# Window attention of a four-layer kernel: values of two windows by one matmul, keys spread from PSUM, bias and loads in a new order

## The chip, the cores and the metric

The kernel runs on the eight cores of one Trainium2 chip. All cores run the same program, each on its own data, and none waits for another. The metric is the device time in microseconds of the slowest core.

## What is computed

The input x has 4 images of 32 channels and 64 x 64 pixels. Four residual layers follow one another, each on the group-normalised x (32 groups, so one group is one channel):

```python
x = x + _L0_conv_ref(_gn(x), ...)   # shifted 8x8 window attention, 4 heads of 8
x = x + _L1_conv_ref(_gn(x), ...)   # quantised 3x3 convolution
x = x + _L2_conv_ref(_gn(x), ...)   # up, leaky ReLU, down
x = x + _L3_conv_ref(_gn(x), ...)   # deformable 3x3 convolution, group norm, ReLU
```

The change touches the first one only:

```python
x = jnp.roll(x, (-SHIFT, -SHIFT), axis=(2, 3))
qkv = jnp.einsum('bchw,oc->bohw', x, qkv_w)
...
attn = jnp.einsum('wnqd,wnkd->wnqk', q, k) * SCALE
attn = attn + bias[None]
attn = attn.reshape(B, nW, NH, N, N) + mask[None, :, None]
attn = jax.nn.softmax(attn, axis=-1).reshape(B * nW, NH, N, N)
out = jnp.einsum('wnqk,wnkd->wnqd', attn, v)
...
out = jnp.einsum('bchw,oc->bohw', out, proj_w) + proj_b[None, :, None, None]
out = jnp.roll(out, (SHIFT, SHIFT), axis=(2, 3))
```

A window is 8 x 8 pixels, 64 tokens. The mask adds -100 between tokens of different zones in the windows of the last row and column.

## The kernel before, in words

Each core has one image; the two cores of an image differ only in which channels of the last layer they produce. The 128 partitions are four quarters of the image's rows (16 rows each) times 32 channels. Of the first layer (attention_layer) a core has 16 pieces: 2 rows of windows (NROW, r) times 8 windows along a row (NW, w) for all four quarters at once. These 16 are the steps n = 8r + w.

The input comes twice: x (unshifted, for the residual) and xw (shifted and cut into windows, one half per row r). Both hold the same values on every partition up to the shift. At the start VectorE takes the statistics of x (L388). From an identity matrix it builds "channel" and "quarter" (L391 to L395), two constants with which one matmul gathers the statistics of a channel over the four quarters (place_stats L146, Norm.tensor L162, aggregate L167, root on ScalarE L181, then L169 and L171). ScalarE normalises xw into R (L495), in two pieces of four windows for row 0 and one for row 1. TensorE projects R to keys and queries (project, L604).

The scores of a step are two matmuls (p = 0, 1), each with a stationary operand LQ and a moving operand RK of 128 partitions (L653). One half of the partitions of LQ holds the queries of two quarters, masked so that only one quarter is seen (ScalarE, copy_queries L514); the other half holds an identity (set_identity, L312). The matching halves of RK hold the keys, spread into four head blocks with zeros elsewhere (L413 on VectorE, L352 on GpSimd, L506 on ScalarE), and the relative position bias (set_bias L307 and L487 for row 0; a DMA that repeats the bias eight times, L332, for row 1). In the last windows a further matmul adds the zone mask (L656) from zones and zone_keys, which VectorE converts to bf16 (L410, L411).

A step then has: maximum (VectorE, L426), subtract (L431), exponential (ScalarE, L526), sum of an earlier step (L436), its reciprocal (L441), the scaling (GpSimd, L357), four transposes (TensorE, L666), their copy (ScalarE, L531), and the values (TensorE, L676). At the end come the output projection (L692), the addition to x (L446) and the statistics for the next layer (L450, L146).

The orders are written out by hand for each engine, and every engine works through its list in order:

- VectorE: for each n maximum(n), total(n-2), subtract(n), invert(n-2); at steps 4 and 5 of row 0 also one key spread of row 1. Ahead of step 0 it makes ten key spreads of row 0: four for windows 0 to 3 on the lower half of the partitions, two on the upper half, and four for windows 4 to 7 on the lower half. All read Ks, which ScalarE copies out of PSUM (copy_keys, L502).
- ScalarE: copies out of PSUM, exponentials, and in row 0 what prepare_row lists: at step 0 the normalisation of row 1, at 1 the value copies of row 0, at 2 to 5 queries and keys of row 1.
- TensorE: transposes(n-3), values(n-5), scores(n+2). scores(n) waits until subtract(n-2) has freed its PSUM bank. The values are projected by project_v (L617): for each window two matmuls of R (64 tokens as stationary operand) with two variants of wv, into the two halves of the partitions. Each variant has zeros for every other head of a pair, so that the result, copied in one piece to Vm (copy_values, L520), is block-shaped for L676. Row 0's come after scores 1 and in step 0, row 1's in quarters at steps 6, 7, 8 and 9.
- keep_warm (L187) issues matmuls whose result nobody reads.
- SP issues all loads in one queue: x in two halves, ident, biasr, xw, wq, wk, masks, wv, zones, zone_keys, wp, wpn, the bias of row 1, then the weights of the later layers ("loads"), for which GpSimd waits at the end of the first layer.

A float32 matmul shows as two records in the trace, a transpose as one.

## Time and profile before

| | us |
|---|---|
| median of 3 runs | 185.09 (184.32 to 185.58) |
| profiled execution | 184.44 |
| its span, slowest core (core 0) | 182.7 |
| its span, fastest core (core 3) | 179.8 |
| TensorE matmul busy, core 0 | 161.2 (88%) |
| VectorE busy | 136.2 (75%) |
| ScalarE busy | 83.2 (46%) |
| GpSimd busy | 47.7 (26%) |

The span runs from the first to the last instruction of a core; the profiled execution's own time is 1.7 us longer. PE is TensorE's matmuls, PEld its weight loads, DVE VectorE, ACT ScalarE, POOL GpSimd, SPq the sequencer that issues DMAs. Times in the rows are us from the start of the span. The busy shares are means over four layers with different limits; where the first layer waits can only be read from its own stretch of the timeline.

### The profile page before, as it was taken

How to read it: one execution, taken by the hardware profiler on the slowest of the kernel's cores; microseconds unless marked ns; L12 is line 12 of the kernel's file. 1: busy time of each engine (PE TensorE's matmuls, PEld its weight loads, DVE VectorE, ACT ScalarE, POOL GpSimd, SP SyncE). 2: the span in 40 equal slices, each digit the busy share in tenths (PEclk: the TensorE clock that was granted, in tenths of full speed). 3: DMA queues.
4: the chain of work that ended last, by engine and by line, in shares of the span. 5: the costliest groups of instructions: out<-in, count | busy, mean ns of one | idle time of the engine just before them, and what ended most of it. 6: DMA issues, size and time to landing. Idle time of an engine off the chain costs nothing. (4 is left out here: it accounts for less than half of the span.)

```text
span 182.7 us, 3783 instructions; the slowest of 8 cores (179.8 to 182.7 us)
## 1 busy us (share of the span) xinstructions
PE 161.2 (88%) x1509; PEld 103.2 (56%) x1509; DVE 136.2 (75%) x270; ACT 83.2 (46%) x172; POOL 47.7 (26%) x52
## 2 busy tenths in 40 slices
PE   0588996999999886999989999999998899999950
PEld 0465773666675872632677777777878432222430
DVE  1789899966995588354877666666567699999783
ACT  3469679866665355331404733333303447134101
POOL 2227065644456008000000000000002102669700
PEclk9999999999999999699999999999999999999996
DMA  4999500000000000000000000000000100000001
GB/s 136 219 237 188 154 0 2 4 2 4 0 0 4 0 0 4 4 0 0 5 0 0 4 0 0 4 0 0 4 0 4 25 7 4 0 0 4 2 0 57
DMA packets 4678, 4.91 MB, mean 27 GB/s; under 512 B 908, under 2 KB 4078, under 8 KB 4660
## 3 DMA queue, kind: packets, MB, share of 16 engines
q1 hardware_dynamic: 4660, 4.66, 10.9%
q8 instruction: 12, 0.20, 0.4%
q14 instruction: 6, 0.05, 0.1%
HBM read 4.27 MB, written 0.26 MB: 25 GB/s over the span
## 5 line engine op out<-in xcount | busy, mean ns | idle before, releaser
L653 PE MATMUL S<-RK,LQ 128*128 128x256 f32 x64 | 19.4, 430 | 2.3 <-DVE D L431 1.2
L1050 ACT ACTIVATE z<-b,bias 92x138 f32<-92x138 f32 x48 | 13.5, 371 | 17.5 <-PE b L1079 17.5
L357 POOL TENSOR_TENSOR E<-E,inv 128x512 f32<-128x512 f32 x15 | 15.7, 1051 | 19.1 <-DVE inv L441 19.1
L1186 POOL TENSOR_SCALAR pad<-x,rstd,shift 32x64 f32<-32x64 f32 x3 | 1.7, 576 | 68.1 <-DVE shift L171 67.9
L918 PE MATMUL acc<-xs,w1s 96*32 96x256 f32 (+1 forms) x216 | 16.6, 467 | 0.3 <-DVE xs L807 0.3
L1004 DVE SCALAR_TENSOR_TENSOR z<-z 92x276 f32<-92x276 f32 x24 | 10.6, 442 | 7.6 <-ACT z L1050 6.3
L653 PEld LDWEIGHTS S<-RK,LQ 128*128 128x128 f32 x64 | 11.9, 207 | 7.1 <-issue 5.7
L1090 PEld LDWEIGHTS b<-db,z 92*74 92x74 f32 x192 | 14.0, 147 | 1.5 <-issue 0.4
L1090 PE MATMUL b<-db,z 92*74 92x64 f32 (+1 forms) x192 | 14.0, 233 | 0.0
L426 DVE TENSOR_REDUCE mx<-S 128x8 f32<-128x512 f32 x16 | 10.9, 681 | 3.7 <-PE S L656 2.8
L1079 PE MATMUL b<-t1s,ub 128*92 128x276 f32 x48 | 13.1, 408 | 0.1
L918 PEld LDWEIGHTS acc<-xs,w1s 96*32 96x32 f32 x216 | 6.8, 115 | 10.2 <-issue 6.4
L531 ACT ACTIVATE PT<-T 128x512 f32<-128x512 f32 x16 | 9.5, 595 | 5.2 <-PE O L676 4.4
L526 ACT ACTIVATE E<-D 128x512 f32<-128x512 f32 x16 | 10.0, 628 | 3.3 <-DVE D L431 3.2
L431 DVE TENSOR_TENSOR D<-S,mx 128x512 f32<-128x512 f32 x16 | 10.9, 680 | 0.1
L436 DVE TENSOR_REDUCE den<-E 128x8 f32<-128x512 f32 x16 | 10.7, 669 | 0.0
L666 PE MATMUL T<-ident,E 128*128 128x128 f32 x64 | 10.1, 280 | 0.3 <-POOL E L357 0.3
L187 PE MATMUL b<-ident 128*128 128x128 f32 x78 | 10.3, 280 | 0.0
L187 PE MATMUL S<-ident 128*128 128x128 f32 x24 | 4.6, 348 | 6.0 <-DMA ident<-in_ident 6.0
L187 PEld LDWEIGHTS b<-ident 128*128 128x128 f32 x78 | 9.3, 192 | 0.9 <-issue 0.8
L1193 POOL TENSOR_TENSOR part_down<-part_down,part_cols 128x512 f32<-128x512 f32 x2 | 6.5, 3233 | 11.7 <-ACT part_down L1357 11.7
L899 ACT ACTIVATE tg<-acc,magic 128x256 f32<-128x256 f32 (+1 forms) x9 | 4.9, 545 | 9.8 <-PE acc L918 9.8
(210 smaller groups left out, 327.2 us busy)
## 6 DMA issues: line engine op xcount, KB each, us to landing
RK<-in_biasr SPq DMA_DIRECT2D x2, 512.0 KB, 8.8
x<-in_x SPq DMA_DIRECT2D x2, 256.0 KB, 3.2
xw<-in_xw SPq DMA_DIRECT2D x1, 512.0 KB, 6.6
pick<-in_pick SPq DMA_DIRECT2D x1, 256.0 KB
out<-y SPq DMA_DIRECT2D x2, 128.0 KB, 1.8
w3p<-in_w3p SPq DMA_DIRECT2D x1, 192.0 KB
w3m<-in_w3m SPq DMA_DIRECT2D x1, 192.0 KB
ub<-in_ub SPq DMA_DIRECT2D x1, 138.0 KB
```

What stands on the lines that cost most here:

```text
L187: nc.tensor.matmul(bank[:, 0:P], operand, operand, start=True, stop=True)
L357: nc.gpsimd.tensor_tensor(per_group(E[i % NW]), per_group(E[i % NW]), spread_out(inv[i % 2]), ALU.mult)\
L426: nc.vector.tensor_reduce(mx[i % 2][:, :], per_group(S[i % 2]), AX_X, ALU.max).then_inc(s["mx_ready"], 1)
L431: nc.vector.tensor_tensor(per_group(D[i % 2]), per_group(S[i % 2]), spread_out(mx[i % 2]), ALU.subtract)\
L436: nc.vector.tensor_reduce(den[i % 2][:, :], per_group(E[i % NW]), AX_X, ALU.add).then_inc(s["den_ready"], 1)
L653: last = nc.tensor.matmul(bank, LQ[r][p][:, w, :, :].rearrange("p b q -> p (b q)"), RK[r][p][:, w, :], start=True, stop=mask is None)
L666: last = nc.tensor.transpose(T[i % 2][:, g, :], E[i % NW][:, P * g:P * g + P], ident[:, :])
L918: last = nc.tensor.matmul(acc[half][g][C * b:C * b + C, columns], wts[:, 3 * g + row, :], xs[:, b, rows.start + row:rows.stop + row, :].re ...
L1004: nc.vector.scalar_tensor_tensor(zk, zk, SLOPE, zk, ALU.mult, ALU.max).then_inc(s["z_ready"], 1)
L1050: nc.scalar.activation(z[c % 2][k][:, a, :], Y[k][0:JB, UPLEN * a:UPLEN * (a + 1)], ACT.Identity, bias=bias[:, k, 2 * c + a:2 * c + a + 1] ...
L1079: nc.tensor.matmul(Y[k][0:JB, 0:2 * UPLEN], ub[:, JB * k:JB * k + JB], t1[c % 2][:, :, :].rearrange("p a i -> p (a i)"), start=True, stop= ...
L1090: last = nc.tensor.matmul(G[c % 2][0:HALF, first + BANDS[k].start:first + BANDS[k].stop], z[c % 2][k][:, a, W * t:W * t + HALF], db[:, k, ...
```

## The change

- wq and wk are one load (wqk). The constants "channel" and "quarter", the query masks (already scaled) and the head masks come by one load (consts). Nothing is built from the identity on VectorE any more.
- The loads are ordered: xw of row 0, consts, xw of row 1, ident, wqk, the bias of row 0 windows 0 to 3 (two transfers), wv, zones, zone_keys, the bias of row 0 windows 4 to 7, wp, wpn, the bias of row 1 (four transfers), x, the later weights. set_bias is gone: all bias blocks come by DMA.
- The first statistics are taken from xw, which holds the same values as x.
- keep_warm at the start has ten matmuls on a zeroed tile warm_in instead of one on ident.
- VectorE spreads the lower half of the keys straight from PSUM as soon as the projection is done. Those of windows 4 to 7, and the two zone conversions, come after step 1. ScalarE copies only the half of the keys that others read.
- All four identity blocks are made by GpSimd, two before the key spreads and two after. GpSimd also zeroes Vm at the start.
- project_v makes the values of two windows by one matmul, four per row, with one wv. ScalarE copies them in four pieces per row, each 64 x 4 x 4 x 8 elements, into the zeroed blocks of Vm. Row 0's matmuls come after scores 1, row 1's all at step 6; row 1's copies are at steps 7 and 8.

```diff
-        wq, wk = mem.sb("wq", [P, P]), mem.sb("wk", [P, P])
-        wv, wp, wpn = (mem.sb(n, [P, 2, P]) for n in ("wv", "wp", "wpn"))
-        masks = mem.sb("masks", [P, 2 + NH])
-        qmask = mem.sb("qmask", [P, 2])
-        biasr = mem.sb("biasr", [P, NH * TOK])
+        wqk = mem.sb("wqk", [P, 2 * P])
+        wq, wk = wqk[:, 0:P], wqk[:, P:2 * P]
+        wv = mem.sb("wv", [P, P])
+        wp, wpn = (mem.sb(n, [P, 2, P]) for n in ("wp", "wpn"))
+        qmask, head_mask = keep["qmask"], keep["head_mask"]
...
+        VALUE_PIECES = [(odd, i) for odd in range(2) for i in range(2)]
...
-        def value_banks(r):
-            return O if r == 0 else (A, Bk)
+        def value_bank(r):
+            return O[0] if r == 0 else A
...
-        def set_bias(copy, u, p, done):
-            o = TOK * (1 - p)
-            copy(RK[u][p][o:o + TOK, :, :],
-                 biasr[o:o + TOK, :].rearrange("p (o k) -> p o k", o=1).broadcast_to([TOK, NW, NH * TOK])).then_inc(done, 1)
...
-            for i in range(NCH):
-                rows = slice(ROWS * i, ROWS * (i + 1))
-                sp.dma_start(x[:, rows, :], d["x"][:, rows, :]).then_inc(x_part[i], 16)
+            sp.dma_start(xw[:, 0, :], d["xw"][:, 0, :]).then_inc(xw_part[0], 16)
+            sp.dma_start(keep["consts"][:, :], d["consts"]).then_inc(s["consts_loaded"], 16)
+            sp.dma_start(xw[:, 1, :], d["xw"][:, 1, :]).then_inc(xw_part[1], 16)
             sp.dma_start(ident[:, :], d["ident"]).then_inc(s["id_loaded"], 16)
-            sp.dma_start(biasr[:, :], d["biasr"]).then_inc(s["bias_loaded"], 16)
-            sp.dma_start(xw[:, :, :], d["xw"]).then_inc(s["xw_loaded"], 16)
-            for dst, name in ((wq, "wq"), (wk, "wk"), (masks, "masks")):
-                sp.dma_start(dst[:, :], d[name]).then_inc(s["w_loaded"], 16)
-            sp.dma_start(wv[:, :, :], d["wv"]).then_inc(s["v_loaded"], 16)
+            sp.dma_start(wqk[:, :], d["wqk"]).then_inc(s["w_loaded"], 16)
+            def move_bias(r, i):
+                for p in range(2):
+                    o, windows = TOK * (1 - p), PARTS[0][i]
+                    sp.dma_start(RK[r][p][o:o + TOK, windows.start:windows.stop, :], d["biasr"][o:o + TOK, :].rearrange("p (o k) -> p o k", o=1)
+                                 .broadcast_to([TOK, len(windows), NH * TOK])).then_inc(bias_moved[r][i], 16)
+            move_bias(0, 0)
+            sp.dma_start(wv[:, :], d["wv"]).then_inc(s["v_loaded"], 16)
             sp.dma_start(zones_in[:, :], d["zones"]).then_inc(s["zones_loaded"], 16)
             sp.dma_start(zone_keys_in[:, :, :], d["zone_keys"]).then_inc(s["zones_loaded"], 16)
+            move_bias(0, 1)
             for dst, name in ((wp, "wp"), (wpn, "wpn")):
-                sp.dma_start(dst[:, :, :], d[name]).then_inc(s["v_loaded"], 16)
-            for p in range(2):
-                o = TOK * (1 - p)
-                sp.dma_start(RK[1][p][o:o + TOK, :, :], d["biasr"][o:o + TOK, :].rearrange("p (o k) -> p o k", o=1)
-                             .broadcast_to([TOK, NW, NH * TOK])).then_inc(s["bias_moved"], 16)
+                sp.dma_start(dst[:, :, :], d[name]).then_inc(s["wp_loaded"], 16)
+            for i in range(2):
+                move_bias(1, i)
+            sp.dma_start(x[:, :, :], d["x"]).then_inc(x_loaded, 16)
...
+            for r in range(NROW):
+                nc.gpsimd.memset(Vm[r][:, :, :], 0.0).then_inc(s["v_zero"], 1)
+            pool.wait_ge(s["v_zero"], NROW)
+            pool.wait_ge(s["consts_loaded"], 16)
             pool.wait_ge(s["id_loaded"], 16)
             pool.wait_ge(s["zones_zero"], 2)
-            set_identity(nc.gpsimd.tensor_copy, 1, 0, s["eye_pool"])
-            pool.wait_ge(s["eye_pool"], 1)
+            for p in range(2):
+                set_identity(nc.gpsimd.tensor_copy, 0, p, s["eye_pool"])
+            pool.wait_ge(s["eye_pool"], 2)
...
+            nc.vector.memset(warm_in[:, :], 0.0).then_inc(s["warm_set"], 1)
             nc.vector.memset(one[:, 0:1], 1.0).then_inc(s["one_set"], 1)
             nc.vector.memset(keep["eps"][:, :], EPS).then_inc(s["one_set"], 1)
-            for i in range(NCH):
-                dve.wait_ge(x_part[i], 16)
-                nc.vector.bn_stats(stats[:, i, :], x[:, ROWS * i:ROWS * i + ROWS, :].rearrange("p y x -> p (y x)"))\
-                    .then_inc(s["bn0"], 1)
-            dve.wait_ge(s["id_loaded"], 16)
-            nc.vector.tensor_reduce(keep["per_channel"][:, :], ident[:, :].rearrange("p (q c) -> p c q", q=NQ), AX_X, ALU.add).then_inc(s["summed"], 1)
-            nc.vector.tensor_reduce(keep["quarter"][:, :], ident[:, :].rearrange("p (q c) -> p q c", q=NQ), AX_X, ALU.add)\
-                .then_inc(s["channel_ready"], 1)
-            dve.wait_ge(s["summed"], 1)
-            nc.vector.tensor_copy(keep["channel"][:, :].rearrange("p (q c) -> p q c", q=NQ),
-                                  keep["per_channel"][:, :].rearrange("p (o c) -> p o c", o=1).broadcast_to([P, NQ, C])).then_inc(s["channel_ready"], 1)
-            dve.wait_ge(s["channel_ready"], 2)
-            dve.wait_ge(s["bn0"], NCH)
+            for r in range(NROW):
+                dve.wait_ge(xw_part[r], 16)
+                nc.vector.bn_stats(stats[:, r, :], xw[:, r, :]).then_inc(s["bn0"], 1)
+            dve.wait_ge(s["consts_loaded"], 16)
+            dve.wait_ge(s["bn0"], NROW)
             place_stats(nc, keep, 0).then_inc(keep["placed_stats"], 1)
-            dve.wait_ge(s["bias_loaded"], 16)
-            set_bias(nc.vector.tensor_copy, 0, 1, s["bias_dve"])
             norm.vector(nc, dve, A)
-            for p in range(2):
-                set_identity(nc.vector.tensor_copy, 0, p, s["eye_dve"])
-            dve.wait_ge(s["w_loaded"], 16 * 3)
-            nc.vector.tensor_scalar(qmask[:, :], masks[:, 0:2], SCALE, None, ALU.mult).then_inc(s["qmask_ready"], 1)
-            dve.wait_ge(s["zones_zero"], 2)
-            dve.wait_ge(s["zones_loaded"], 32)
-            nc.vector.tensor_copy(zones[0:NZONE, :], zones_in[:, :]).then_inc(s["zones_ready"], 1)
-            nc.vector.tensor_copy(zone_keys[0:NZONE, :, :], zone_keys_in[:, :, :]).then_inc(s["zones_ready"], 1)
-            def spread(r, part, windows, h):
+            def spread(r, source, part, windows, h):
                 nc.vector.tensor_scalar(RK[r][part.start // TOK][part, windows.start:windows.stop, TOK * h:TOK * h + TOK],
-                                        Ks[part, TOK * windows.start:TOK * windows.stop].rearrange("p (w q) -> p w q", q=TOK),
-                                        masks[part, 2 + h:3 + h], None, ALU.mult).then_inc(s["k_spread"], 1)
-            for i, p, heads in ((0, 0, range(NH)), (0, 1, [h for h in range(NH) if h not in POOL_HEADS[0]]), (1, 0, range(NH))):
-                dve.wait_ge(s["k_copied"], i + 1)
-                part, windows = slice(TOK * p, TOK * p + TOK), PARTS[0][i]
+                                        source[part, TOK * windows.start:TOK * windows.stop].rearrange("p (w q) -> p w q", q=TOK),
+                                        head_mask[part, h:h + 1], None, ALU.mult).then_inc(s["k_spread"], 1)
+            def spread_part(i, p, heads):
+                if p == 0:
+                    dve.wait_ge(s["k_done"], i + 1)
+                else:
+                    dve.wait_ge(s["k_copied"], i + 1)
                 for h in heads:
-                    spread(0, part, windows, h)
+                    spread(0, Ks if p else KEY_BANKS[i], slice(TOK * p, TOK * p + TOK), PARTS[0][i], h)
+            spread_part(0, 0, range(NH))
+            spread_part(0, 1, [h for h in range(NH) if h not in POOL_HEADS[0]])
...
+                    if n == 1:
+                        spread_part(1, 0, range(NH))
+                        dve.wait_ge(s["zones_zero"], 2)
+                        dve.wait_ge(s["zones_loaded"], 32)
+                        nc.vector.tensor_copy(zones[0:NZONE, :], zones_in[:, :]).then_inc(s["zones_ready"], 1)
+                        nc.vector.tensor_copy(zone_keys[0:NZONE, :, :], zone_keys_in[:, :, :]).then_inc(s["zones_ready"], 1)
                     if r == 0 and w in VECTOR_SPREAD_AT:
                         dve.wait_ge(s["k_copied"], 3)
-                        spread(1, slice(0, TOK), PARTS[1][0], VECTOR_SPREAD_AT[w])
+                        spread(1, KEY_BANKS[2], slice(0, TOK), PARTS[1][0], VECTOR_SPREAD_AT[w])
...
+            dve.wait_ge(x_loaded, 16)
...
-            act.wait_ge(s["bias_loaded"], 16)
-            set_bias(copy, 0, 0, s["bias_act"])
...
-                nc.scalar.activation(Ks[:, cols], KEY_BANKS[i][:, cols], ACT.Copy).then_inc(s["k_copied"], 1)
+                part = slice(0, TOK) if i == 2 else slice(TOK, P)
+                nc.scalar.activation(Ks[part, cols], KEY_BANKS[i][part, cols], ACT.Copy).then_inc(s["k_copied"], 1)
...
-            def copy_values(r, half):
-                act.wait_ge(s["v_done"], 2 * r + half + 1)
-                nc.scalar.activation(Vm[r][:, 4 * half:4 * half + 4, :].rearrange("p w c -> p (w c)"), value_banks(r)[half][:, :], ACT.Copy)\
-                    .then_inc(s["v_copied"], 1)
+            def copy_values(r, pairs):
+                act.wait_ge(s["v_zero"], NROW)
+                act.wait_ge(s["v_done"], r + 1)
+                for odd, i in pairs:
+                    dst = Vm[r][TOK * i:TOK * i + TOK, odd:NW:2, :].rearrange("p w (c i d) -> p w c i d", i=2, d=HD)[:, :, :, i, :]
+                    src = value_bank(r)[TOK * odd:TOK * odd + TOK, :].rearrange("p (w c i d) -> p w c i d", w=NW // 2, i=2, d=HD)[:, :, :, i, :]
+                    nc.scalar.activation(dst, src, ACT.Copy).then_inc(s["v_copied"], 1)
...
-                    if n in (NW, NW + 2):
-                        copy_values(1, n // (NW + 1))
+                    if n in (NW - 1, NW):
+                        copy_values(1, VALUE_PIECES[2 * (n - NW + 1):2 * (n - NW + 2)])
...
-            pe.wait_ge(s["id_loaded"], 16)
-            keep_warm(nc, S[0], ident[:, :], 1)
-            pe.wait_ge(s["channel_ready"], 2)
+            pe.wait_ge(s["warm_set"], 1)
+            keep_warm(nc, S[0], warm_in[:, :], 10)
+            pe.wait_ge(s["consts_loaded"], 16)
             pe.wait_ge(keep["placed_stats"], 1)
             norm.tensor(nc, A)
-            keep_warm(nc, S[0], ident[:, :], 4)
-            pe.wait_ge(s["w_loaded"], 16 * 3)
+            keep_warm(nc, S[0], warm_in[:, :], 4)
+            pe.wait_ge(s["id_loaded"], 16)
+            pe.wait_ge(s["w_loaded"], 16)
...
-            def project_v(r, half, windows=range(0, NW // 2)):
-                if half == 0 and r > 0:
+            def project_v(r):
+                if r > 0:
                     pe.wait_ge(s["q_copied"], 3 * QCOPIES)
-                elif r > 0:
-                    pe.wait_ge(s["k_copied"], 3)
-                    pe.wait_ge(s["k_act"], NH)
-                bank = value_banks(r)[half][:, :]
-                for w in windows:
-                    for i in range(2):
-                        last = nc.tensor.matmul(bank[TOK * i:TOK * i + TOK, P * w:P * w + P], R[r][:, 4 * half + w, :],
-                                                wv[:, i, :], start=True, stop=True)
-                if windows.stop == NW // 2:
-                    last.then_inc(s["v_done"], 1)
+                for w in range(0, NW, 2):
+                    last = nc.tensor.matmul(value_bank(r)[:, TOK * w:TOK * w + P], R[r][:, w:w + 2, :].rearrange("p w q -> p (w q)"), wv[:, :],
+                                            start=True, stop=True)
+                last.then_inc(s["v_done"], 1)
...
-                    pe.wait_ge(s["eye_dve"], 2)
-                    pe.wait_ge(s["bias_act"], 1)
-                    pe.wait_ge(s["bias_dve"], 1)
+                    pe.wait_ge(s["eye_pool"], 2)
+                    pe.wait_ge(bias_moved[0][0], 32)
                 if n == NW // 2:
...
                     pe.wait_ge(s["spread"], POOL_SPREAD[1])
+                    pe.wait_ge(bias_moved[0][1], 32)
                 if n == NW:
...
                     pe.wait_ge(s["spread"], POOL_SPREAD[2])
-                    pe.wait_ge(s["eye_pool"], 2)
-                    pe.wait_ge(s["bias_moved"], 32)
+                    pe.wait_ge(s["eye_pool"], 4)
+                    pe.wait_ge(bias_moved[1][0], 32)
+                    pe.wait_ge(bias_moved[1][1], 32)
...
-            pe.wait_ge(s["v_loaded"], 16 * 3)
             scores(0, 0, 0)
             scores(1, 0, 1)
-            project_v(0, 0)
+            pe.wait_ge(s["v_loaded"], 16)
+            project_v(0)
             for r in range(NROW):
                 for w in range(NW):
...
                         project_out(0, PARTS[0][n % 2])
                     if n + 2 < NROW * NW:
                         scores(n + 2, *divmod(n + 2, NW))
-                    if n == 0:
-                        project_v(0, 1)
-                    if NW - 2 <= n < NW + 2:
-                        i = n % 2
-                        project_v(1, n // NW, range(NW // 4 * i, NW // 4 * (i + 1)))
+                    if n == NW - 2:
+                        project_v(1)
...
```

## Rows read from the trace of the kernel before

**Rows 1.** Spans and mean granted clock of single cores.
```profile
core 0: 182.7 us, clock 0.981
...
core 1: 179.9 us, clock 0.992
```

**Rows 2.** Timeline, VectorE, core 0, end of the first layer (start us, us, instruction).
```profile
62.46 0.23 DVE L146 TENSOR_TENSOR placed<-stats,quarter 128x72 f32<-128x72 f32 x1
```

**Rows 3.** Timeline, core 0, 0 to 11 us; in brackets idle time before, and its releaser.
```profile
3.87 1.29 DVE L388 BATCH_NORM_STATS2 stats<-x 128x6 f32<-128x512 f32 x2 [2.99 <-DMA x<-in_x]
...
5.98 0.38 DVE L391 TENSOR_REDUCE per_channel<-ident 128x32 f32<-128x128 f32 x1 [0.83 <-DMA ident<-in_ident]
...
6.01 1.03 POOL L312 COPY LQ<-ident 64x1024 f32<-64x1024 f32 x1 [4.41 <-DMA ident<-in_ident]
...
7.17 0.21 DVE L146 TENSOR_TENSOR placed<-stats,quarter 128x48 f32<-128x48 f32 x1
7.20 1.91 ACT L487 ACTIVATE RK<-biasr 64x2048 f32<-64x2048 f32 x1 [4.99 <-DMA biasr<-in_biasr]
7.29 1.21 DVE L307 COPY RK<-biasr 64x2048 f32<-64x2048 f32 x1
...
8.43 0.36 DVE L167 BATCH_NORM_AGGREGATE mv<-A 128x2 f32<-128x48 f32 x1
...
9.13 0.29 ACT L181 ACTIVATE root<-mv,eps 128x1 f32<-128x1 f32 x1
...
9.86 1.09 ACT L495 ACTIVATE R<-xw,shift,rstd 128x256 f32<-128x256 f32 x2 [0.43 <-DVE shift L171]
```

**Rows 4.** Timeline, core 0, 11 to 21 us.
```profile
11.38 0.54 DVE L411 CAST zone_keys<-zone_keys_in 6x768 bf16<-6x768 f32 x1
...
11.91 0.38 ACT L502 ACTIVATE Ks<-Bk 128x256 f32<-128x256 f32 x1 [0.96 <-PE Bk L604]
...
12.33 5.14 DVE L413 TENSOR_SCALAR RK<-Ks,masks 64x256 f32<-64x256 f32 x10 [0.40 <-ACT Ks L502]
...
12.68 1.68 ACT L514 ACTIVATE LQ<-A,qmask 64x256 f32<-64x256 f32 x4 [0.39 <-PE A L604]
...
15.04 3.75 PE L653 MATMUL S<-RK,LQ 128*128 128x256 f32 x8 [0.69 <-DVE RK L413]
...
17.39 0.67 DVE L426 TENSOR_REDUCE mx<-S 128x8 f32<-128x512 f32 x1
...
20.93 0.69 DVE L426 TENSOR_REDUCE mx<-S 128x8 f32<-128x512 f32 x1 [0.69 <-PE S L653]
```

**Rows 5.** Timeline, core 1, 9 to 20 us.
```profile
9.50 1.09 ACT L495 ACTIVATE R<-xw,shift,rstd 128x256 f32<-128x256 f32 x2 [0.43 <-DVE shift L171]
...
14.69 1.97 PE L653 MATMUL S<-RK,LQ 128*128 128x256 f32 x8 [1.10 <-DVE RK L413]
...
19.69 0.68 DVE L426 TENSOR_REDUCE mx<-S 128x8 f32<-128x512 f32 x1
```

**Rows 6.** One line's instructions: count, duration ns min/median/max, first and last start.
```profile
L413 DVE TENSOR_SCALAR RK<-Ks,masks x12: 336/695/1886, 12.3 to 30.5; 64x256 f32<-64x256 f32 x10, 64x512 f32<-64x512 f32 x2
...
L431 DVE TENSOR_TENSOR D<-S,mx x16: 670/680/692, 18.1 to 52.6; 128x512 f32<-128x512 f32 x16
```

**Rows 7.** Busy time by stretch: us, PE, PEld, DVE, ACT, POOL; clock, DMA, GB/s.
```profile
24.93:34.60 9.67, 7.79 (x55) 5.14 (x55) 9.67 (x19) 9.33 (x16) 6.29 (x6) 1.00 0.01 3
34.60:45.39 10.79, 10.79 (x102) 7.26 (x103) 7.96 (x17) 7.02 (x13) 4.80 (x5) 1.00 0.01 2
45.39:53.31 7.92, 7.92 (x71) 5.62 (x70) 7.83 (x17) 4.70 (x10) 3.54 (x4) 1.00 0.00 0
```

**Rows 8.** Timeline, TensorE, core 0: full-width matmuls of 128 columns.
```profile
60.82 1.73 PE L187 MATMUL S<-ident 128*128 128x128 f32 x14
```

**Rows 9.** The bias of row 1: its issue in the timeline, and its landing (DMA issues).
```profile
6.54 1.41 SPq L332 DMA_DIRECT2D RK<-in_biasr x2
...
RK<-in_biasr SPq DMA_DIRECT2D x2, 512.0 KB, 8.8
```

61 lines of the change are left out of this document (34 added, 27 removed).

## The prediction, made before any run of the changed kernel

> **What bounds the kernel now.** I read the cores first. The span runs from 179.9 to 182.7 us and the profile shown is core 0, the slowest [rows 1]. The eight cores never wait for each other, so the time is that of the slowest, and a gain counts only on the cores at that end. The change stays inside the first layer, whose last statistics are placed on core 0 at 62.5 us [rows 2]. All that follows waits for the first layer's last statistics, so what the first layer ends earlier comes off the end one for one. I therefore read the timeline of the first layer from its start, and asked at each step what ended last.
>
> Start [rows 3]: the statistics of x end at 5.16 (3.87 + 1.29). Then VectorE waits until 5.98 for the identity, and builds from it the constants by three operations until 7.13. The placed statistics end at 7.38. Behind them stand two copies of the bias, 1.21 us on VectorE and 1.91 on ScalarE. The one ends at 8.50, and the aggregate starts only at 8.43. The other ends at 9.11, and the root starts only at 9.13, though the aggregate ended at 8.79. The first normalised piece starts at 9.86.
>
> Projections to scores [rows 4]: ScalarE's key copy starts at 11.91, 2.05 us after that piece. VectorE's ten key spreads run from 12.33 to 17.47. The first scores start at 15.04, when six are done, and the first maximum at 17.39, when all ten are done. So four spreads that only window 4 needs delay window 0. The maximum of step 2 starts at 20.93.
>
> Middle: from 24.93 to 34.60 (steps 4 to 7) ScalarE is busy for 9.33 of 9.67 us [rows 7]. It copies queries and keys of row 1 beside its own work.
>
> Row 1: steps 8 to 11, which carry pieces of the value projection, take 10.79 us, with TensorE busy for all of it. Steps 12 to 15 take 7.92 us [rows 7]. That is 2.70 against 1.98 us for one step.
>
> **Part 1, the loads and the statistics.** The new queue starts with one half of xw (256 KB), the constants (69 KB) and the other half (256 KB): 581 KB. Before, the two halves of x and the identity were 576 KB, and the identity had landed by 5.98 [rows 3]. I take 5.9 for the second half of xw. Bounds are 5.2, where x's second half was consumed, and 7.2, when the fifth transfer, the bias, let ScalarE go. Then 0.69 for the second statistics and 0.25 for placing with its gap: placed at 6.85 instead of 7.38. The three constant operations are gone, and so are both bias copies. From placed to aggregate I take 0.8 (matmul and hop), from aggregate to root 0.4, from root to the normalised piece 0.73 (9.13 to 9.86). So the piece starts at 8.78 instead of 9.86: **1.1 us**. On core 1 it started at 9.50 [rows 5], so there the gain is 0.7.
>
> GpSimd now makes all four identity copies. The two of row 0 follow the identity's landing, 1.03 us each [rows 3], from about 6 to 8.1, ahead of the keys at 10 or later. GpSimd's two clearings of Vm (128x1024 each, some 1 us as that copy) end near 3.7, before the identity lands. Both are hidden.
>
> **Part 2, TensorE's clock.** The same eight score records take 3.75 us on core 0 from 15.04 [rows 4] and 1.97 us on core 1 from 14.69 [rows 5]. The granted-clock row says 1.00 for both, but the records are those of the 1.2 and the 2.4 GHz level. Before its slow records core 0 had run the normalising matmul, four keep-warm and four projection matmuls in the 7.7 us behind the placed statistics. The change puts ten matmuls on a zeroed tile at the very start. At the lower level they last until about 5.5, then TensorE idles to about 7. I take it that this brings the upper level before the projections on all cores. The unknown is whether zeros and the gap of 1.5 us allow that; no row shows it. It is worth 0.2 in the normalising matmul, 0.5 in the first key projection and 0.85 in the first scores.
> The Trainium skill (TensorE: Matmul & The Clock Gate, Part 1) says that the lower clock is the state at rest and that sustained matmuls release it. By that the early block does its work; by core 0's rows, where nine matmuls did not, it may fail.
>
> **Part 3, keys from PSUM.** VectorE now starts at the projection's end and not after ScalarE's copy: 0.4 us earlier. With part 1 that is 10.8 at the lower clock, 10.1 at the upper. The price of a spread is the question. From SBUF twelve took 0.336 to 1.886 us [rows 6], and the ten of 256 columns 5.14 together, 0.51 each, with GpSimd beside them. From PSUM the 512-column subtract is 0.68 us in all sixteen cases (0.670 to 0.692), whatever GpSimd does [rows 6]. A 256-column spread from PSUM then lies between 0.34 (the best from SBUF, and half of 0.68) and 0.94 (half of 1.886). I take 0.41, near the PSUM row with its fixed part.
> The Trainium skill (VectorE: DVE Perf Modes, Mode 2×_2P) says that a float32 tensor_scalar reads SBUF through both ports, and cannot do so from PSUM. The shortest row, 0.336, agrees; by that rule alone eight spreads would lose 0.07 each, 0.6 in all. The rows say that beside GpSimd the double port brings no such time.
>
> Six spreads before the first scores: 4 x 0.41 + 2 x 0.5 (these still from SBUF) = 2.65. At the upper clock the first scores start at 10.1 + 2.65 = 12.75 (before 15.04). ScalarE's query copies end about 12.25 (key copy 0.4, then 1.68 [rows 4]). The first maximum follows after 1.15: 13.9 instead of 17.39, **3.5 us** earlier.
>
> **Part 4, what comes back.** Four spreads and both zone casts now stand between steps 1 and 2, where VectorE has no gap: 4 x 0.41 + 0.54 for the larger cast [rows 4] + 0.21 for the smaller (as the placing [rows 3], also a short operation) = 2.4 us. Steps 0 and 1 are four operations of 0.68, 2.75 us. So step 2 starts at 13.9 + 2.75 + 2.4 = 19.05 instead of 20.93, **1.9 us** earlier on core 0. On core 1 it was 19.69 [rows 5], so 0.7. The spread of step 4 drops from 1.886 to 0.68, but in steps 4 to 7 ScalarE is full and its work is the same, so I count that at nothing. If ScalarE were not the bound there it would give 1.2 more.
>
> **Part 5, values.** A row had sixteen matmuls of 64 columns of weights, and has four of 128 now, eight records. A full-width record costs 1.73 / 14 = 0.124 [rows 8], so they are 1.0 us (bounds 0.7, what a quarter of the old work adds to a step, and 2.1, at the lower clock). In row 1 four steps had 0.72 extra each, 2.9 us. Now one step carries it all, 1.0 + 0.1. Gain **1.8 us**, 0.8 to 2.2 by the bounds. The four short copies of values (64 x 128 elements, some 0.3 each from 0.42 for 256 elements) equal the two of 0.6 that they replace. In row 1 TensorE was full, so this gain is real there; in row 0 it is hidden behind part 4's VectorE work.
>
> **The bias by DMA.** Scores 0 now wait for two transfers of 256 KB, sixth and seventh in SP's queue. The first of the two of 512 KB before was issued at 6.54 [rows 9] as the fourteenth, one for each 0.45 us; so the new ones go at about 3.0 and 3.7. The two before landed a median 8.8 us after issue [rows 9], behind 1.75 MB; now 0.77 MB lies ahead. I take 10 us, bounds 7.2 (the old bias load, with less ahead) and 14.1 (8.8 from the seventh's issue, and 1.6 for a slower one of the two). Everything on TensorE is queued behind this wait, and VectorE and ScalarE follow it. The weights of the values come next in the queue, and are waited for only behind scores 1; x itself, last of this layer's loads, is needed only when the first results are added at the layer's end.
>
> **Sum.** 1.9 + 1.8 = 3.7 us on core 0. Its profiled execution took 184.44 us (span 182.7 and 1.7 around it), and would take 180.7. The median of the runs shown is 185.09, so I say **181.4 us**. Own range of this case: 180.3 to 182.6. Core 1 gains 2.5 and stays ahead.
>
> **Rivals.**
> A. The clock stays low until row 0 runs. The piece starts at 8.78, scores at 13.45, the first maximum at 15.4, the second at 17.35, step 2 at about 20.9: nothing gained there on core 0. Only part 5 is left: **183.3 us**. For it: core 0's slow records at 15.04 after long activity. Against it: core 1's fast ones. 0.25.
> B. The bias lands late (14.1) and scores 0 wait 1.4 us for it: **182.8 us**. Against it: less data ahead. 0.1.
> C. Spreads from PSUM cost 0.94, as the slowest SBUF row. Eight stand on the path, four before the first scores and four after step 1: 8 x 0.53 = 4.2, and the spread of step 5 grows from no less than 0.34 to 1.89, of which ScalarE's work covers little: 1.2. That is 185.1 - 3.7 + 5.4 = **186.8 us**, slower. The change stops paying at 0.41 + 3.7 / 8 = 0.87 us for a spread. Against it: every PSUM row of VectorE is even. 0.07.
> D. The gain is larger: ScalarE's full stretch is partly slack, and the 1.2 us of step 4 count. **180.2 us**. 0.08.
> The forecast itself has 0.5.
>
> **Numbers.** Range 179.8 to 184.2: it holds the forecast, A, B and D with their spread and leaves out C. A difference under 1% can hardly be told from none in this kernel. Faster by over 1% (under 183.24): forecast 0.5, D 0.08, 0.06 of B and 0.08 of A, together 0.72. Within 1%: the rest of A and of B, 0.2. Slower: 0.08.
>
> **What would show it.** The first normalised piece at 8.5 to 8.8, scores 0 at 12.5 to 13 and eight records in about 2 us, the first maximum near 13.9, spreads of 0.41 from PSUM with no spread in their durations, step 2 near 19, no step of row 1 over 2.2 us but one near 3. Wrong if TensorE waits for the bias at scores 0, if the projections still show 0.63 us records, if VectorE waits in step 2, or if the last statistics of the layer end later than 59 us on the slowest core.

## The result, and the profile after

| | median us | ratio to before, 95% interval |
|---|---|---|
| before | 185.1 | 1 |
| changed | 182.13 (181.62 to 182.43) | 0.986 (0.982 to 0.991) |

The prediction was 181.4, range 179.8 to 184.2, with 0.72 on a gain of more than 1%. The time is 0.7 us off, but the forecast had two terms, and only one of them came: 1.8 us for row 1 (measured 2.05). The other, 1.9 us up to step 2, did not show at all.

The cores after, as [rows 1]; core 1 is now the slowest, core 2 the fastest:
```profile
core 1: 179.8 us, clock 0.967
core 2: 176.3 us, clock 0.982
```

The timeline of the start on core 1, as [rows 3] to [rows 5]:
```profile
1.04 3.84 PE L187 MATMUL S<-warm_in 128*128 128x128 f32 x20 [1.04 <-DVE warm_in L392]
...
7.28 0.69 DVE L397 BATCH_NORM_STATS2 stats<-xw 128x6 f32<-128x512 f32 x1 [2.48 <-DMA xw<-in_xw]
...
7.76 2.12 POOL L311 COPY LQ<-ident 64x1024 f32<-64x1024 f32 x2 [4.38 <-DMA ident<-in_ident]
8.08 0.78 DVE L146 TENSOR_TENSOR placed<-stats,consts 128x48 f32<-128x48 f32 x1
...
10.81 1.09 ACT L494 ACTIVATE R<-xw,shift,rstd 128x256 f32<-128x256 f32 x2 [0.43 <-DVE shift L171]
...
11.55 1.19 PE L606 MATMUL Bk<-R,wqk 128*128 128x256 f32 x2
...
12.78 1.65 DVE L404 TENSOR_SCALAR RK<-Bk,consts 64x256 f32<-64x256 f32 x4 [2.01 <-PE Bk L606]
...
15.37 1.99 PE L650 MATMUL S<-RK,LQ 128*128 128x256 f32 x8 [0.59 <-ACT LQ L514]
...
16.54 0.69 DVE L421 TENSOR_REDUCE mx<-S 128x8 f32<-128x512 f32 x1 [1.46 <-PE S L650]
...
19.20 1.64 DVE L404 TENSOR_SCALAR RK<-T,consts 64x256 f32<-64x256 f32 x4
```
Read it against the prediction's own list. VectorE waits for the second half of xw until 7.28, not 5.9. Placing takes 0.78 us, where it took 0.21 before; GpSimd's identity copies run beside it. The first normalised piece starts at 10.81, later than before on this core (9.50). The first projection still has the long records (1.19 for the pair, 1.06 for the next; the last four records, 1.39 together, are partly short). Only then does the new order pay: VectorE starts 1.97 us behind the piece, the four spreads from PSUM take 1.65 us, 0.41 each as forecast, and the first scores follow 4.56 us behind the piece (5.18 before).

Busy time by stretch on core 1: step 2 to 8, step 8, steps 9 to 14 (columns as [rows 7]):
```profile
21.36:35.20 13.84, 10.57 (x59) 7.40 (x60) 12.66 (x27) 11.40 (x21) 7.60 (x8) 0.88 0.34 94
35.20:38.05 2.85, 2.85 (x27) 2.29 (x26) 1.99 (x4) 2.76 (x6) 1.41 (x2) 1.00 0.00 0
38.05:49.94 11.89, 11.89 (x105) 8.42 (x104) 11.80 (x24) 8.45 (x17) 5.47 (x7) 1.00 0.01 2
```
One step of row 1 takes 2.85 us and the other six 1.98 each; before, four took 2.70.

To compare cores, and runs whose loads landed at different times, I read the same marks from the timelines of all eight cores (the first piece is ScalarE's, the others are VectorE's). "Step 2" is the start of its maximum, and so on. Medians in us:

| | statistics end | first piece | first maximum | step 2 | step 8 | step 15 | layer's last statistics |
|---|---|---|---|---|---|---|---|
| before | 5.38 | 9.82 | 17.36 | 20.80 | 34.47 | 51.27 | 62.56 |
| changed | 7.69 | 10.57 | 16.30 | 21.12 | 34.49 | 49.23 | 60.53 |

The whole gain of the layer, 2.0 us, arises between step 8 and step 15 (16.8 against 14.7 us, the same on every core). Up to step 8 nothing is gained. Behind the layer, where the code is the same, a core takes 118.5 us, and in some profiles a few cores take 120.0: cores 0, 6 and 7 of the profile before, none of this one. On those three TensorE's granted clock fell in the second layer, on core 0 to 0.50 from 74 to 76 us, where core 1 has 1.00. Ten of the fourteen kernels profiled here have one to three such cores, some with and some without the change, so these 1.5 us are not given to the change. What lets the clock fall on one core and not on the next is open.

### The profile page after: what moved, and what is told of

Read it like the earlier page. It is cut to its first block and busy times, and to the rows that moved or that the text cites. A ratio compares the mean times of both kernels' runs of the same rounds, so it can differ in the third digit from the quotient of the medians.

```text
span 179.8 us, 3731 instructions; the slowest of 8 cores (176.3 to 179.8 us)
## 1 busy us (share of the span) xinstructions
PE 158.9 (88%) x1479; PEld 104.3 (58%) x1479; DVE 131.0 (73%) x264; ACT 81.9 (46%) x175; POOL 51.2 (29%) x56
## 5 line engine op out<-in xcount | busy, mean ns | idle before, releaser
L650 PE MATMUL S<-RK,LQ 128*128 128x256 f32 x64 | 18.1, 406 | 3.7 <-DVE D L426 2.2
L913 PE MATMUL acc<-xs,w1s 96*32 96x256 f32 (+1 forms) x216 | 15.9, 451 | 0.3 <-DVE xs L802 0.3
L650 PEld LDWEIGHTS S<-RK,LQ 128*128 128x128 f32 x64 | 11.2, 197 | 8.3 <-issue 5.6
L421 DVE TENSOR_REDUCE mx<-S 128x8 f32<-128x512 f32 x16 | 10.8, 676 | 3.6 <-PE S L650 2.1
L181 ACT ACTIVATE root<-mv,eps 128x1 f32<-128x1 f32 x4 | 1.2, 295 | 24.4 <-DVE mv L167 24.4
L663 PEld LDWEIGHTS T<-ident,E 128*128 128x128 f32 x64 | 7.8, 146 | 3.6 <-POOL E L366 1.2
```

What stands on the lines that cost most here:

```text
L421: nc.vector.tensor_reduce(mx[i % 2][:, :], per_group(S[i % 2]), AX_X, ALU.max).then_inc(s["mx_ready"], 1)
L650: last = nc.tensor.matmul(bank, LQ[r][p][:, w, :, :].rearrange("p b q -> p (b q)"), RK[r][p][:, w, :], start=True, stop=mask is None)
L663: last = nc.tensor.transpose(T[i % 2][:, g, :], E[i % NW][:, P * g:P * g + P], ident[:, :])
L913: last = nc.tensor.matmul(acc[half][g][C * b:C * b + C, columns], wts[:, 3 * g + row, :], xs[:, b, rows.start + row:rows.stop + row, :].re ...
```

## The experiments

All are edits of the changed kernel but the second. Ratios are to the kernel before.

**Values undone.** project_v, its weights, copies and places as before.
```diff
-                    if n == NW - 2:
-                        project_v(1)
+                    if n == 0:
+                        project_v(0, 1)
+                    if NW - 2 <= n < NW + 2:
+                        i = n % 2
+                        project_v(1, n // NW, range(NW // 4 * i, NW // 4 * (i + 1)))
...
```


> The changed kernel with the value projection, its weights, its copies and its places in the order as before; GpSimd's clearing of Vm is gone too. My theory (TensorE sets the pace of row 1): steps 8 to 11 take 2.70 us each again, the stretch from the subtract of step 8 to that of step 15 grows from 14.74 to about 16.8, and the time is 2.0 us longer than the changed kernel's, near 184.1. Rival (the gain of the change sits in the start, and the values are hidden): under 0.5 us.

Measured: ratio 0.995 (0.992 to 0.998), median 183.3. Steps 8 to 15, core 2:
```profile
34.88:51.68 16.80, 16.80 (x154) 11.50 (x155) 13.88 (x29) 10.68 (x20) 6.77 (x8) 1.00 0.01 1
```
TensorE is busy for all 16.80 us, as forecast, and so on all eight cores (16.80 against 14.74). In time the step is 0.9% or 1.6 us, where I expected 2.0. The rest of the change, alone, is worth 0.5%.

**Values alone**, in the kernel before.
```diff
-                for w in windows:
-                    for i in range(2):
-                        last = nc.tensor.matmul(bank[TOK * i:TOK * i + TOK, P * w:P * w + P], R[r][:, 4 * half + w, :],
...
+                for w in range(0, NW, 2):
+                    last = nc.tensor.matmul(value_bank(r)[:, TOK * w:TOK * w + P], R[r][:, w:w + 2, :].rearrange("p w q -> p (w q)"), wv[:, :],
...
```


> The kernel before with the new value projection alone (with the clearing of Vm by GpSimd at the start). My theory: 2.0 us faster than before, near 183.1, with the start and row 0 as before up to step 2, since row 0's values are hidden behind VectorE's work or save no more than 0.5. Rival (both parts are needed, as the row-1 steps are then set by something else): no difference.

Measured: 0.986 (0.981 to 0.990), the same as the whole change. Core 0, step 2 to 8 and 8 to 15:
```profile
19.86:33.07 13.21, 11.18 (x65) 7.44 (x66) 13.21 (x27) 12.80 (x24) 7.33 (x7) 1.00 0.05 15
33.07:47.81 14.74, 14.74 (x130) 10.71 (x129) 13.80 (x29) 11.21 (x22) 7.31 (x8) 1.00 0.01 2
```
The layer's last statistics are at 59.19 (median), 1.3 us earlier than with the whole change. In row 0 it gains as well: step 2 to 8 takes 13.2 us on all eight cores, not 13.7. I had hidden row 0's part entirely. The earlier step 2 (19.95 against 20.80 in the median) is mostly something else. From the first maximum to step 2 six cores take 2.64 us here, and three before: the cores whose first eight score records, which come ahead of the values, are short (1.97 us). Where these are long (3.7), it is 3.2 to 3.4 here and 3.5 to 4.2 before.

**The second half of xw ahead of the constants.**
```diff
-            sp.dma_start(keep["consts"][:, :], d["consts"]).then_inc(s["consts_loaded"], 16)
             sp.dma_start(xw[:, 1, :], d["xw"][:, 1, :]).then_inc(xw_part[1], 16)
+            sp.dma_start(keep["consts"][:, :], d["consts"]).then_inc(s["consts_loaded"], 16)
```


> The changed kernel with the second half of xw loaded before the constants. In the changed kernel the second statistics start between 5.7 and 7.6 us on the cores, where the kernel before had 4.5 to 5.5. Theory 1 (the transfer of short rows, 552 bytes, in front of it holds it up): second statistics near 5.0 on most cores, placing then waits for the constants near 6, and the first normalised piece starts 1 us earlier than in the changed kernel; 1 us faster, 181.1. Theory 2 (what follows in the queue, the bias in 1 KB pieces, shares the DMA engines with it): no more than 0.3 us.

Measured: 0.980 (0.975 to 0.986). Core 0:
```profile
1.16 0.42 SPq L317 DMA_DIRECT2D xw<-in_xw  x1
...
5.00 0.69 DVE L397 BATCH_NORM_STATS2 stats<-xw 128x6 f32<-128x512 f32 x1 [0.21 <-DMA xw<-in_xw]
...
5.95 0.21 DVE L146 TENSOR_TENSOR placed<-stats,consts 128x48 f32<-128x48 f32 x1 [0.25 <-DMA consts<-in_consts]
```
The second statistics end at 5.37 in the median (7.69), the first piece is 2.1 us earlier and the layer ends at 58.67, 1.9 us earlier. VectorE now waits 0.25 us for the constants, which is little. In time it is 1.0 us, as expected, but the interval overlaps that of the changed kernel.

**Constants padded to rows of 1,024 bytes**, order unchanged.
```diff
-            "consts": mem.sb("consts", [P, P + NQ + 2 + NH]),
+            "consts": mem.sb("consts", [P, 2 * P]),
...
```


> The changed kernel with the constants padded from 138 to 256 columns, so that their rows are 1,024 bytes and not 552; the order of loads as in the changed kernel. If the odd row length is what holds up the second half of xw: its statistics start at 5.5 or earlier on most cores though 59 KB more lie ahead, and the time is 1.5 us shorter, as with the constants behind it. If it is the place in the queue, whatever the rows: no earlier than in the changed kernel (6.5 to 8), and the time the same or up to 0.5 us longer.

Measured: 0.985 (0.978 to 0.992); the statistics end at 6.92. Seven other runs with this order of loads and nothing held have medians from 6.68 to 7.69, the five with both halves in front (of x or of xw) 5.28 to 5.69. So it is the place in the queue, not the row length: theory 1 falls in its reason, though its order was right. The changed kernel's own profile, at 7.69, is the latest of its group; a difference of up to 1 us in the start between two of these kernels can be the spread of the loads alone.

**What follows is held back.**
```diff
+            sp.wait_ge(xw_part[1], 16)
             move_bias(0, 0)
```


> The changed kernel with SP holding everything behind the weights (the bias transfers and on) until the second half of xw has landed. Padding the constants changed nothing, putting them behind xw did. If what follows in the queue holds up the second half of xw by sharing the engines: its statistics end at 5.4 to 5.8 in place of 6.7 to 7.7 (medians of the runs with this order of loads), and the time is 1 us shorter unless the bias then lands late for the first scores. If its place behind the constants alone does it: no change of the statistics, and the bias lands 1 to 2 us later, still before the first scores.

Measured: 0.985 (0.980 to 0.991). Core 7:
```profile
6.55 0.69 DVE L398 BATCH_NORM_STATS2 stats<-xw 128x6 f32<-128x512 f32 x1 [1.71 <-DMA xw<-in_xw]
```
The statistics end at 6.37 in the median, between the two groups. What follows may account for part; the spread within the group is as large, so I count it as undecided. Why a transfer of 69 KB between the halves costs over 1 us stays open.

**No early block.**
```diff
-            keep_warm(nc, S[0], warm_in[:, :], 10)
```


> The changed kernel without the ten early matmuls. If they bring TensorE's upper level by the first scores (as the prediction assumed in part), the eight first score records take 3.7 us in place of 2.0 on most cores, the first maximum is 0.8 us later, and the time 0.8 to 1.5 us longer. If they end too early to matter (projections show 0.63 us records in the changed kernel as in the one before), nothing changes beyond 0.3 us.

Measured: 0.989 (0.985 to 0.992). The intervals of this and of the changed kernel overlap, and the layer ends no later (59.94 against 60.53). Core 0:
```profile
10.61 1.19 PE L605 MATMUL Bk<-R,wqk 128*128 128x256 f32 x2
...
14.43 1.99 PE L649 MATMUL S<-RK,LQ 128*128 128x256 f32 x8 [0.39 <-ACT LQ L514]
```
The first scores have the short records without the block too, and the first projections the long ones, on all eight cores. The ten matmuls bought nothing that shows: see the clock below.

**Spreads from ScalarE's copy again.**
```diff
-                if p == 0:
-                    dve.wait_ge(s["k_done"], i + 1)
-                else:
-                    dve.wait_ge(s["k_copied"], i + 1)
+                dve.wait_ge(s["k_copied"], i + 1)
...
-                    spread(0, Ks if p else KEY_BANKS[i], slice(TOK * p, TOK * p + TOK), PARTS[0][i], h)
+                    spread(0, Ks, slice(TOK * p, TOK * p + TOK), PARTS[0][i], h)
```


> The changed kernel with every key spread read from ScalarE's copy in SBUF again (ScalarE copies all 128 partitions). In the changed kernel the first scores start 4.5 us behind the first normalised piece and step 2 10.5 behind it. My theory (a spread from PSUM is 0.41 us and even, one from SBUF 0.5 to 0.6 beside GpSimd, and starts 0.4 later): first scores at 4.9 to 5.2, the four spreads behind step 1 take 2.0 or more in place of 1.64 beside GpSimd's identity copies, step 2 at 11.3, and the spread of step 4 is 1.8 us again; the time up to 1 us longer. Rival (the double port wins where GpSimd rests): the spreads take 0.34 and step 2 is no later than 10.8.

Measured: 0.988 (0.982 to 0.993). Core 2:
```profile
13.36 2.50 DVE L404 TENSOR_SCALAR RK<-Ks,consts 64x256 f32<-64x256 f32 x6 [2.48 <-ACT Ks L499]
...
19.77 1.61 DVE L404 TENSOR_SCALAR RK<-Ks,consts 64x256 f32<-64x256 f32 x4
```
The scores come 5.05 us behind the piece on most cores, 4.56 with PSUM: 0.5 us, as expected. The price of a spread goes by what GpSimd does. The four behind step 1 take 1.61 us on core 2, where GpSimd's identity copies still run, and 1.12 on core 0, where they have ended (16.86 + 2.13):
```profile
16.86 2.13 POOL L311 COPY LQ<-ident 64x1024 f32<-64x1024 f32 x2
...
19.65 1.12 DVE L404 TENSOR_SCALAR RK<-Ks,consts 64x256 f32<-64x256 f32 x4
```
Single records from SBUF last 0.33 to 0.34 us with GpSimd at rest and up to 0.70 to 0.83 beside it. From PSUM they are even, in the changed kernel on core 1 (count, then ns min/median/max):
```profile
L404 DVE TENSOR_SCALAR RK<-T,consts x4: 467/468/468, 19.2 to 20.4; 64x256 f32<-64x256 f32 x4
```
So reading PSUM gains the wait for the copy, and the duration only beside GpSimd; with GpSimd at rest SBUF is the cheaper source, as the rival said. Step 2 is still 10.8 to 11.8 us behind the piece, against 10.55. The 11.8 are three cores whose first eight score records are long again (3.75 us). TensorE stood 0.56 us ahead of them, but so it did on core 6, whose records are short; what decides between the two is not shown. The spread of step 4 is 1.42 to 1.65 us here, and the stretch from step 2 to 8 is 13.2 on six of eight cores all the same.

**Spreads and casts ahead of step 0 again**, still from PSUM.
```diff
+            spread_part(1, 0, range(NH))
...
-                    if n == 1:
-                        spread_part(1, 0, range(NH))
...
```


> The changed kernel with the four spreads of windows 4 to 7 and the two zone casts ahead of step 0 again, as before (still from PSUM). Theory A (the prediction's part 4: the move takes them out of the way of the first maximum, but VectorE has no gap behind it, so it pays 2.4 us there for at most 1.2 us of waiting for the first scores): first maximum 1.2 us later, but step 2 1.0 to 1.2 us earlier than in the changed kernel counted from the first normalised piece (9.4 in place of 10.5), and the time 1 us shorter. Rival (the move gains, as the change intends): step 2 later than 10.8 and the time longer by 1 us or more.

Measured: 0.975 (0.967 to 0.982). Core 2:
```profile
12.24 1.65 DVE L404 TENSOR_SCALAR RK<-Bk,consts 64x256 f32<-64x256 f32 x4 [2.01 <-PE Bk L605]
13.92 0.62 DVE L404 TENSOR_SCALAR RK<-Ks,consts 64x256 f32<-64x256 f32 x2
14.58 1.65 DVE L404 TENSOR_SCALAR RK<-T,consts 64x256 f32<-64x256 f32 x4
...
17.23 0.67 DVE L426 TENSOR_REDUCE mx<-S 128x8 f32<-128x512 f32 x1
...
19.86 0.68 DVE L426 TENSOR_REDUCE mx<-S 128x8 f32<-128x512 f32 x1
```
Step 2 comes 9.6 us behind the piece on all cores but one, and not 10.5. Ahead of step 0 the four spreads lie beside the first scores, where VectorE idled 1.46 us; behind step 1 nothing hides them. That part of the change costs 1.0 us by this mark. The time fell by 2.1 us; the profile has the rest in its earlier first piece (9.25 against 10.57), which is the spread of the loads.

**Identity copies held until the statistics are placed.**
```diff
             pool.wait_ge(s["zones_zero"], 2)
+            pool.wait_ge(keep["placed_stats"], 1)
```


> The changed kernel with GpSimd's identity copies of row 0 held until the statistics are placed. In the changed kernel placing takes 0.7 to 1.1 us beside them, 0.2 in the kernel before. If the copies slow it: placing is 0.21 to 0.25 us again, the first normalised piece comes 0.5 to 0.8 us earlier behind the end of the second statistics (2.3 us in place of 2.85), and so does all that follows; the copies end 2.2 us behind the placing, before the keys are there. If the tile it now reads, the loaded constants, is what slows it, placing stays at 0.7 or more.

Measured: 0.981 (0.970 to 0.991). Core 2:
```profile
5.72 0.21 DVE L146 TENSOR_TENSOR placed<-stats,consts 128x48 f32<-128x48 f32 x1
...
7.35 2.13 POOL L311 COPY LQ<-ident 64x1024 f32<-64x1024 f32 x2 [3.96 <-issue]
7.44 0.96 DVE L171 SCALAR_TENSOR_TENSOR shift<-mv,rstd 128x1 f32<-128x1 f32 x1
```
Placing is 0.21 again on all eight cores, so the copies did slow it. But now they start beside the shift, one element per partition, and that takes 0.96 us and not 0.16. It ends when the first of the two copies does (7.44 + 0.96 = 8.40; half of 2.13 behind 7.35 is 8.42). The piece comes 2.66 us behind the statistics (2.85): of 0.6 us only 0.2 was gained, the rest moved.

**Casts behind step 4.**
```diff
-                    if n == 1:
-                        spread_part(1, 0, range(NH))
-                        dve.wait_ge(s["zones_zero"], 2)
...
+                    if n == 4:
+                        dve.wait_ge(s["zones_zero"], 2)
...
```


> The changed kernel with the two zone casts moved from behind step 1 to behind step 4. They are needed by the scores of step 7. My theory (steps 4 to 7 are paced by ScalarE, so VectorE has room there): step 2 comes 0.75 us earlier (9.8 behind the first normalised piece in place of 10.55), the stretch from step 2 to step 8 stays at 13.2, so the first layer ends 0.75 us earlier. Rival (VectorE is as full there): the stretch grows to 13.9 and nothing is gained.

Measured: 0.992 (0.989 to 0.996), no gain over the change. Core 2:
```profile
25.27 1.44 DVE L462 CAST zones<-zones_in 6x128 bf16<-6x128 f32 x1
25.29 1.13 PE L651 MATMUL S<-RK,LQ 128*128 128x256 f32 x4
25.60 1.04 POOL L366 TENSOR_TENSOR E<-E,inv 128x512 f32<-128x512 f32 x1
```
Step 2 is 0.6 us earlier, but step 2 to 8 takes 14.4 to 15.0 us and not 13.2. The small cast, 0.20 us in the changed kernel, takes 1.44 and ends (26.71) about as GpSimd's scaling ends (26.64). I had expected a loss of 0.75 at worst.

**Combined, and combined with sixteen early matmuls.** xw first, spreads ahead, casts behind step 4, copies held until the shift is done.
```diff
+            pool.wait_ge(norm.steps, 3)
...
-            keep_warm(nc, S[0], warm_in[:, :], 10)
+            keep_warm(nc, S[0], warm_in[:, :], 16)
```


> The changed kernel with four of the findings together: the second half of xw ahead of the constants, the spreads of windows 4 to 7 ahead of step 0, the zone casts behind step 4, and GpSimd's identity copies held until the shift is computed. Counted behind the end of the second statistics: piece at 2.0 (2.85 in the changed kernel), first scores 4.5 later, first maximum 1.7 later, step 2 2.65 later. Statistics end at 5.4, step 2 at 16.3 (median over the cores, 21.1 in the changed kernel), the first layer at 56.3 (60.5), time 178 us. If the casts or the earlier start meet ScalarE's full stretch, step 2 to step 8 grows from 13.2 to 13.9 and the time is 178.7.

> The combined kernel with sixteen matmuls in the early block in place of ten, so that it ends near 6.3, about when the statistics are placed. If the gap behind the ten is what lets TensorE's level fall, the projections show 0.37 us records on nearly all cores in place of 0.63, and the first scores come 0.5 us earlier behind the first piece (4.0 in place of 4.5); 0.5 us shorter. Rival: the level falls again between the block and the projections, or the block delays the gathering matmul; no change or 0.3 us longer.

Measured: combined 0.975 (0.969 to 0.980), with sixteen 0.971 (0.966 to 0.975), medians 180.0 and 178.6. Core 0 of the second:
```profile
1.04 5.18 PE L187 MATMUL S<-warm_in 128*128 128x128 f32 x32 [1.04 <-DVE warm_in L393]
6.92 0.39 PE L162 MATMUL A<-placed,consts 128*128 128x48 f32 x2 [0.70 <-DVE placed L146]
...
9.22 0.67 PE L607 MATMUL Bk<-R,wqk 128*128 128x256 f32 x2 [0.95 <-ACT R L495]
```
Combined: step 2 at 16.07, close to the 16.3 expected, but step 2 to 8 takes 15.0 us, as with the casts behind step 4 alone, so the layer ends at 57.03 and not 56.3. The combination carries that loss, and in time it is no better than the spreads ahead alone (0.975 for both). With sixteen matmuls all eight cores have the short projection records (five of eight with ten). On five cores whose statistics were early the block outlasts them, and the gathering matmul comes up to 1.8 us behind the placed statistics; its layer ends later in the median (57.77), but evenly: 58.32 on the last core against 59.52. The two intervals overlap. A version with the casts back in place was not run.

## Why the prediction was right, and where not

- **Part 5, values: right.** 1.8 us forecast, 2.05 measured between steps 8 and 15 on every core; undone it goes, alone it comes. The eight full-width records of a row last 1.05 us (1.0). The copies are dearer: four in 1.59 us, not 1.2. "Hidden in row 0" was wrong: there it is worth another 0.5 us in the kernel before, between steps 2 and 8.
- **Part 1, the loads: this step failed.** I set the landing of the second half of xw by the bytes ahead of it (5.9). It was 7.28 on core 1, and the statistics ended at 7.69 in the median. With the halves adjacent it is 5.4. The bound from 5.2 to 7.2 was too narrow: four of eight cores lie above it. (The bias load behind the 7.2 was the fourth transfer before, not the fifth.)
- **Part 1, "both are hidden": wrong for the copies.** They hide in time, but hold VectorE's placing for 0.5 to 0.9 us on seven of eight cores.
- **Part 2, the clock: this step failed too, and cost nothing against before.** The granted clock of core 1 after:
```profile
0.00:5.00 5.00, 3.84 (x20) 3.65 (x20) 0.88 (x4) 1.49 (x2) 2.85 (x8) 1.00 0.47 120
5.00:9.00 4.00, 0.00 (x0) 0.02 (x1) 1.47 (x2) 0.00 (x0) 1.18 (x2) 0.79 0.83 188
9.00:12.00 3.00, 2.92 (x11) 2.66 (x12) 0.70 (x3) 1.39 (x3) 0.89 (x1) 0.50 1.11 201
```
  The block did bring the upper level: its twenty records take 3.84 us, 0.19 each, where eight of them at the lower level take 2.04, 0.26 each. TensorE then idled 4.1 us, as the loads were late, not the 1.5 us of the forecast, and the clock was at 1.2 GHz for the first two projections. The Trainium skill (TensorE: Matmul & The Clock Gate, Part 1) names rest as the state of the lower clock; the row agrees. The first eight score records took 1.97 to 2.24 us on all eight cores, with and without the block, where before they did so on three of eight. What brought that is not isolated; with the spreads from SBUF it was five of eight.
- **Part 3, spreads: the price was right** (four in 1.65 us, 0.41), and rival C is out. The sum took 0.5 for one from SBUF; the two left there took 0.62 together. What PSUM replaces is dearer only beside GpSimd.
- **Part 4: right in form.** The spreads and casts behind step 1 took 2.2 us (19.20 to 21.36; forecast 2.4), and the move costs 1.0 against leaving them. Step 2 came at 21.36 on core 1 and 21.12 in the median, not 19.05. Up to there the gain was nothing (20.80 before), as in rival A, though for the loads more than for the clock. On core 1 the 2.31 us that are missing are 1.38 in the loads, 0.63 in the placing and 0.59 between the piece and the first scores; 0.33 came back behind the first maximum.
- **Steps 4 to 7: right in the number.** The cheaper spread of step 4 (0.69 for 1.89 us) was counted at nothing. Step 2 to 8 is 0.5 us shorter (13.19 against 13.67 on core 0 before), but it is 13.2 with the new values and the old spreads too, and with the old values and the new spreads. Either is enough, and together they bring no more. The forecast named ScalarE as full there; its row has VectorE busy for all 9.67 us as well [rows 7]. On two cores the stretch was longer (13.84, 14.68).
- **The bias** never held up the first scores; rival B is out. On core 1 ScalarE's query copies released them.
- **Sum: near by luck.** 1.9 + 1.8 was forecast; measured were 0 up to step 8 and 2.05 behind it in the layer, by the medians of the cores. The span of the slowest core fell by 2.9 us. Half of that, 1.45 us, is the layer's end (62.69 on core 0 before, 61.24 on core 1 after). The other 1.44 lies behind it, where core 0 took 120.0 us in the profile before, with its clock fallen in the second layer, and core 1 takes 118.5 now. The change does not touch that code. So the total came within 0.7 us of the forecast though its first term did not show: the clock behind the layer happened to fill the gap. In the first layer rival A, which kept only part 5, described what happened better than the forecast did.

## What to carry to other kernels

Put back to back the loads whose last byte releases the first computation, and check their landing, not the sum of bytes. Work moved off a wait is worth the wait only until the next gap closes: ahead of step 0 four spreads lay in a gap of 1.5 us, behind step 1 in none. An operation that is hidden by time can still hold another engine's short operation; look at the durations of what runs beside it. And check a total that comes out near by its terms: here the one that failed was covered by something that the change does not touch.

## What the runs showed of the hardware

- Short VectorE operations that read SBUF stretch to about the end of a GpSimd operation beside them: placing 0.21 to between 0.71 and 1.07, the shift of one element 0.16 to 0.96, a cast of 6 x 128 elements 0.20 to 1.44, a key spread from SBUF 0.34 to between 0.70 and 0.83 us. VectorE's maxima, sums and subtracts beside the same GpSimd scaling stayed at 0.63 to 0.69, and a key spread from PSUM at 0.47. The Trainium skill (GPSIMD Engine Reference, Specifications) says that the two share their way to SBUF, with contention for VectorE instructions in a two-port mode or with two SBUF inputs. The placing and the shift, with two inputs each, fit, and so does the spread of step 4 before (1.886).
- Work moved behind step 1 left TensorE idle there, and on two of eight cores its clock fell just then:
```profile
24.31:28.50 4.19, 4.19 (x15) 2.75 (x14) 3.50 (x9) 3.08 (x6) 2.81 (x4) 0.59 0.57 181
```
  This is core 1, after 2.05 us without a matmul; the stretch from step 2 to 8 took 13.84 us there and 14.68 on core 6, against 13.19 on core 2. With the spreads ahead it was 13.2 on all eight. It was so too with the values undone, where the spreads stand behind step 1 but TensorE has more to do beside them. The idle time ahead of that matmul tells the kernels apart: it is 2.05 us on every core of the changed kernel and of five of its variants, and two to five cores of each take longer than 13.2; it is 0.98 us on every core with the values undone and 0.19 with the spreads ahead, and no core does. With the spreads from SBUF it differs by core: of the three cores at 2.0 us two take longer, of the five at 0.9 to 1.8 us none.
- The granted clock of the kernel before reads 1.00 on core 0 from 15.04 to 18.79 us also, while eight records there take the 3.75 us of the lower level [rows 4]. So at the start of this kernel the length of the records tells the level, and the column does not.
